# A second probability tile per head turned by VectorE through DRAM, in a two-layer attention and MLP kernel

## The edit

Two tiles of each head (2 and 3) take the way through DRAM, and TensorE transposes tiles 0 and 1 only. There are two buffers of VectorE's transposes and two landing places. The data lands where the remainder will stand, and the remainder is made in place from a contiguous high part. To have it contiguous, all transposes of the probabilities write in the column order that the DMA leaves, and the two evictions of the head's output put the columns back. The loads from DRAM now wait until the output bank of the head before has been evicted (`taken["o"]`). Both remainders stand in GpSimd's order between the second and the third normalisation. Both VectorE transposes stand after the fourth, ahead of the projection that is followed by PV of tile 2. In the opening, matmuls on `ones` (IDLE) are put in, and one load of x is split later.

```diff
+TURNED = 2
 def opening_order():
     return [
-        ("CTS", 0), ("CTS", 1), ("XS", 0, 0, 2), *k0, *k1, e0[0], e0[1], ("XS", 0, 1, 0), e0[2], r0[0], e0[3], r0[1],
-        ("ST", 0, 0), r0[2], e1[0], r0[3], ("ST", 0, 1), e1[1], ("ST", 0, 2), e1[2], ("ST", 0, 3), r1[0], e1[3],
-        *r1[1:],
+        ("IDLE", 14), ("CTS", 0), ("CTS", 1), ("XS", 0, 0, 2), *k0, *k1, e0[0], e0[1], e0[2], r0[0], e0[3], r0[1],
+        ("ST", 0, 0), r0[2], e1[0], r0[3], ("XS", 0, 1, 0), ("ST", 0, 1), e1[1], ("IDLE", 2), ("ST", 0, 2), e1[2], ("IDLE", 3),
+        ("ST", 0, 3), r1[0], e1[3], *r1[1:], ("IDLE", 6),
     ]
 # first_layers_order
+    idle = [("IDLE", 4)] if first else []
-        *at[0], ("XP", 0), *opening, ...
+        at[0][0], at[0][1], *idle, at[0][2], at[0][3], ("XP", 0), *opening, ...
-        ... ("V", 1, 0), ("TZ", 0),
+        ... ("V", 1, 0), ("TZ", 0, 0), ("TZ", 0, 1),
 # head
-    t, v = [("T", b, h, j) for j in range(NT - 1)], [("PV", b, h, j, odd) for j in range(NT)]
+    t, v = [("T", b, h, j) for j in range(NT - TURNED)], [("PV", b, h, j, odd) for j in range(NT)]
-    tz = [("TZ", ahead[1])] if turn else []
-    mid = [v[2], *g2] if g1 else [*g2, v[2]]
-    return [t[0], s[0], t[1], s[1], *g0, v[0], t[2], n[0], s[2], *g1, v[1], n[1], s[3], ("TD",), n[2], *mid, n[3],
-            *g3, *tz, *g4, v[3], *g5]
+    tz = [("TZ", ahead[1], q) for q in range(TURNED)] if turn else []
+    return [t[0], s[0], t[1], s[1], *g0, v[0], n[0], s[2], *g1, v[1], n[1], ("TD", 0), s[3], ("TD", 1), n[2], *g2, n[3], *tz,
+            *g3, v[2], *g4, v[3], *g5]
 # SyncE
-                sp.wait_ge(turn_done, n + 1)
-                sp.dma_start(blocks[k]..., turned...).then_inc(turn_stored, 16)
-                sp.wait_ge(turn_stored, n * 16 + 32)
-                sp.wait_ge(turn_split, n + 1)
-                sp.dma_start(across..., blocks[k]...).then_inc(turn_landed, 16)
+                for q in range(TURNED):
+                    sp.wait_ge(turn_done, turns * TURNED + (q + 1))
+                    sp.dma_start(blocks[k][q]..., turned[q]).then_inc(turn_stored[q], 16)
+                sp.wait_ge(taken["o"], heads + 1)
+                for q in range(TURNED):
+                    sp.wait_ge(turn_stored[q], turns * 16 + 32)
+                    sp.dma_start(across[q][1]..., blocks[k][q]...).then_inc(turn_landed[q], 16)
 # GpSimd
-                        pool.tensor_tensor(p_last[1].rearrange("p (i a r) -> p a i r", i=NT, a=4),
-                                           across.rearrange("p (a i r) -> p a i r", a=4, i=NT),
-                                           p_last[0].bitcast(F32).rearrange("p (i a r) -> p a i r", i=NT, a=4),
-                                           ALU.subtract).then_inc(turn_split, 1)
+                        hi, lo = across[e[1]]
+                        pool.tensor_tensor(lo, lo.bitcast(F32), hi.bitcast(F32), ALU.subtract).then_inc(turn_split, 1)
 # TensorE
-            pe.wait_ge(ident_done, 4)
+            pe.wait_ge(ident_done, 2)
+            def turn4(n, src):
+                dst = tr_ps[n % 2][:, :].rearrange("p (a i r) -> p i a r", a=4, i=NT)
+                for i in range(NT):
+                    last = nc.tensor.transpose(dst[:, i], src(i), ident[:, :])
+                last.then_inc(full["t"], 1)
+                    if op == "IDLE":
+                        for k in range(e[1]):
+                            nc.tensor.matmul(bank[6][:, 0:P], ones[:, :], ones[:, :], start=True, stop=True)
+                    elif op == "CTS":
+                        if pair == 0:
+                            pe.wait_ge(ident_done, 4)
 # ScalarE
+                        nc.scalar.activation(hi, lo.bitcast(F32), ACT.Copy).then_inc(hi_done, 1)
-                        nc.scalar.activation(o_t[0][:, e[1], e[2]], o_ps[:, :], ACT.Copy).then_inc(hi_done, 1)
+                        nc.scalar.activation(by_quarter(o_t[0][:, e[1], e[2]]), o_ps[:, :].rearrange("p (a i r) -> p a i r", a=4, i=NT),
+                                             ACT.Copy).then_inc(hi_done, 1)
 # VectorE
+                        src = prob[:, u, :, j * P:(j + 1) * P].rearrange("p i (r c) -> p c i r", c=4)
+                        V.transpose(turned[q].rearrange("p (c i r) -> p c i r", c=4, i=NT), src)\
+                            .then_inc(turn_done, 1)
-                        low(part(o_t, e[1], e[2]), o_ps[:, :], at["hi"], taken["o"])
+                        low([by_quarter(v) for v in part(o_t, e[1], e[2])],
+                            o_ps[:, :].rearrange("p (a i r) -> p a i r", a=4, i=NT), at["hi"], taken["o"])
```

More of the change, by code:

```diff
@@ L42 @@
 MIN_START = 3.4e38
-AREA = 96 * 256
+AREA, MLP_END = 96 * 256, 80 * 256
 def tiles(op, *ix, n=NT):
@@ L100, in first_layers_order @@
     return [
-        *at[0], ("XP", 0), *opening, xm[0][0], st[0][0], xm[0][1], *summed, at[1][0], at[1][1], st[0][1], xm[0][2], *ternary[0:1],
+        at[0][0], at[0][1], *idle, at[0][2], at[0][3], ("XP", 0), *opening, xm[0][0], st[0][0], xm[0][1], *summed, at[1][0], at[1][1], st[0][1], xm[0][2], *ternary[0:1],
         at[1][2], at[1][3], st[0][2], *ternary[1:2], *before, xm[0][3], st[0][3], ("LN", 0), *behind, xm[1][0],
@@ L107, in first_layers_order @@
         ("Q", 0, 0), ("LN", 1), ("V", 0, 0), s[0][0][0], s[0][0][1], ("Q", 0, 1), ("V", 0, 1), xt[1][0], n[0][0][0], s[0][0][2], xt[1][1],
-        n[0][0][1], s[0][0][3], xt[1][2], n[0][0][2], n[0][0][3], xt[1][3], ("V", 1, 0), ("TZ", 0),
+        n[0][0][1], s[0][0][3], xt[1][2], n[0][0][2], n[0][0][3], xt[1][3], ("V", 1, 0), ("TZ", 0, 0), ("TZ", 0, 1),
     ]
@@ L188 @@
 MOVES = {
-    "MASK": {"step": 1}, "LN": {"xn": NT}, "XP": {"xp": NT}, "BIAS": {"biased": 1},
+    "IDLE": {}, "MASK": {"step": 1}, "LN": {"xn": NT}, "XP": {"xp": NT}, "BIAS": {"biased": 1},
     "W0_ABS": {"total": 1}, "W0_SUM": {"pj": 1, "step": 2}, "TERNARY": {"step": 1, "tern": 1},
@@ L197 @@
     "GU": {"gu": 1, "sg": 1, "ab": 1}, "KEEP": {"kept": NR, "step": 7}, "HALVES": {"hi": NR, "hs": NR},
-    "DN": {"yf": 1}, "TZ": {"tz": 1, "zw": 16}, "TD": {"hi": 1, "zr": 16, "td": 1},
+    "DN": {"yf": 1},
 }
@@ L211, in moves @@
         return {"step": (1, 3)[e[2] - 1]}
+    if e[0] == "TZ":
+        return {"tz": 1, f"zw{e[2]}": 16}
+    if e[0] == "TD":
+        return {"hi": 1, "td": 1, f"zr{e[1]}": 16}
     if e[0] == "CTS":
@@ L281, in build @@
             pass
-        with nc.sbuf_tensor("turned", [P, 4, S // 4], F32) as turned:
+        with nc.sbuf_tensor("turned0", [P, S], F32) as turned0:
             pass
@@ L307, in build @@
         w0 = sb("w0", [P, KD, D], F32R)
+        with nc.sbuf_tensor("turned_at", [P, MLP_END - S], F32R), nc.sbuf_tensor("turned1", [P, S], F32) as turned1:
+            pass
         area = sb("area", [P, AREA], F32R)
@@ L323, in half_views @@
             return out, at + 2 * n
-        mlp_end = 80 * 256
+        mlp_end = MLP_END
         ctx_t, at = half_views(mlp_end, 2, KC, S)
@@ L343, in build @@
         wq, at = half_views(at, KD, HPG * DH)
-        p_last, at = half_views(at, S)
-        across = area[:, at:at + S].bitcast(F32)
-        assert at + S <= mlp_end
+        across = []
+        for q in range(TURNED):
+            halves, at = half_views(at, S)
+            across.append(halves)
+        turned = [turned0[:, :], turned1[:, :]]
+        assert at <= mlp_end - S
         v_s = [v_all[:, :, k] for k in range(2)]
@@ L373, in build @@
                  "yf": (6, 7, 4, 5)}
-        blocks = [nc.dram_tensor(f"blocks{k}", (4, P, P), F32, kind="Internal").ap() for k in range(2)]
+        blocks = [[nc.dram_tensor(f"blocks{k}{q}", (4, P, P), F32, kind="Internal").ap() for q in range(TURNED)] for k in range(2)]
         def sem(name):
@@ L393, in build @@
         stored = [sem("stored0"), sem("stored1")]
-        turn_done, turn_stored, turn_landed, turn_split = (sem(f"turn_{k}") for k in ("done", "stored", "landed", "split"))
+        turn_done, turn_split = sem("turn_done"), sem("turn_split")
+        turn_stored, turn_landed = ([sem(f"turn_{k}{q}") for q in range(TURNED)] for k in ("stored", "landed"))
         setup_landed, bqk_landed = sem("setup_landed"), sem("bqk_landed")
@@ L442, in part, with by_quarter @@
             return [v[(slice(None), *ix)] for v in halves]
+        def by_quarter(v):
+            return v.rearrange("p (i a r) -> p a i r", i=NT, a=4)
         def stand(eng):
@@ L491, in turn_blocks @@
             def turn_blocks(pair, k, n):
-                n = n + pair * TURNS
-                sp.wait_ge(turn_done, n + 1)
-                stand(sp)
-                sp.dma_start(blocks[k].rearrange("a (m c) n -> (a m) (c n)", c=4), turned.rearrange("p c n -> p (c n)"))\
-                    .then_inc(turn_stored, 16)
-                sp.wait_ge(turn_stored, n * 16 + 32)
-                sp.wait_ge(turn_split, n + 1)
-                stand(sp)
-                sp.dma_start(across.rearrange("q (a n) -> q a n", a=4), blocks[k].rearrange("a q n -> q a n"))\
```

(48 more changed lines are left out.)

## The program it belongs to

```python
x = x + xattn0(layernorm(x), ctx)      # energy = q k^T of the context, softmax, applied to x
x = x + ffn0(layernorm(x))             # ternary 512 x 512 weight, bias
x = x + xattn1(layernorm(x), ctx, mask)
x = x + ffn1(layernorm(x))             # silu(gate) * up, two of four kept, down; inner size 2048

# xattn1: 16 query heads of 128, 8 key/value heads
q = (text @ Wq) ; k = (ctx @ Wk) ; v = (ctx @ Wv)      # k, v shared by two query heads
scores = einsum('bhtd,bhsd->bhts', q, k) / sqrt(128)
attn = softmax(where(mask, scores, -inf))
out = einsum('bhts,bhsd->bhtd', attn, v).transpose(...) @ Wo
```

## The kernel as it stood

| | before |
|---|---|
| time, median of 3 | 1588.55 us |
| profiled execution: its time / its span | 1588.67 us / 1586.5 us |
| TensorE matmuls, busy (share) | 1551.8 us (98%), 7426 instructions |
| VectorE / ScalarE / GpSimd, busy | 950.8 us (60%) / 770.7 us (49%) / 676.5 us (43%) |
| mean granted TensorE clock | 0.998 |
| transposes of probabilities on TensorE (L718 from prob) | 864, 129.7 us busy |
| chain that ended last | TensorE 87%, VectorE 5%, ScalarE 3%, GpSimd 2% |
| DMA `blocks<-turned` | 56 issues, 256 KB, median 2.0 us to landing |
| DMA `area<-blocks` | 56 issues, 256 KB, median 2.8 us to landing |

### Profiler output for the unedited kernel

How to read it: one execution, slowest core, us unless ns; L and a number is a source line. 1 busy time by engine, 2 the same in 40 slices (tenths; PEclk the granted TensorE clock), 3 DMA queues, 4 the chain that set the end, 5 groups by cost and what they waited for, 6 DMA issues and landing times.

```text
span 1586.5 us, 22764 instructions
## 1 busy us (share of the span) xinstructions
PE 1551.8 (98%) x7426; PEld 1271.8 (80%) x7426; DVE 950.8 (60%) x2014; ACT 770.7 (49%) x1480; POOL 676.5 (43%) x625
## 2 busy tenths in 40 slices
PE   6999999999999999999999999999999999999998
PEld 5877888788888788888877788888888878888886
DVE  6866666566666564445577666666666565535534
ACT  6566555555555532332346655555555554432321
POOL 4534534444443363442445444443442441742632
PEclk9999999999999999999999999999999999999999
DMA  4012212211211120220230122212221110210201
GB/s 177 36 44 77 70 42 76 71 63 40 70 54 40 54 80 0 80 65 15 79 141 17 49 69 70 70 40 64 76 69 40 40 67 27 80 54 26 67 0 53
DMA packets 57705, 93.40 MB, mean 59 GB/s; under 512 B 3856, under 2 KB 33040, under 8 KB 57488
## 3 DMA queue, kind: packets, MB, share of 16 engines
q1 hardware_dynamic: 57328, 90.98, 17.4%
q10 hardware_dynamic: 288, 1.31, 0.2%
HBM read 73.40 MB, written 18.87 MB: 58 GB/s over the span
## 4 chain that ended last, share of the span: by engine, by line
PE 87%; DVE 5%; ACT 3%; POOL 2%; issue 2%; DMA 0%; POOLq 0%; DVEq 0%; ACTq 0%
PE bank L699 59%; PE bank L837 11%; PE bank L874 10%; PE bank L718 7%; PE bank L796 1%; ACT xn L961 1%; DVE area L1032 1%; POOL x L629 1%; DVE xn L1190 1%; POOL prob L641 0%; DVE prob L1124 0%; POOL area L663 0%; ACT prob L918 0%; DMA prob<-in_L_xattn_Wqk 0%; ACT area L936 0%
## 5 line engine op out<-in xcount | busy, mean ns | idle before, releaser
L699 PE MATMUL bank<-xt,area 128*128 128x512 f32 x2304 | 538.3, 390 | 1.8 <-DVE prob L1168 1.4
L699 PE MATMUL bank<-area 128*128 128x512 f32 (+1 forms) x2160 | 532.0, 380 | 4.0 <-DVE area L1032 1.4
L699 PEld LDWEIGHTS bank<-xt,area 128*128 128x128 f32 x2304 | 431.0, 188 | 92.5 <-DVE prob L1168 2.2
L699 PEld LDWEIGHTS bank<-area 128*128 128x128 f32 x2160 | 368.3, 189 | 66.0 <-DVE area L1032 2.3
L641 POOL TENSOR_SCALAR prob<-prob,srec,any_valid 128x512 f32<-128x512 f32 x256 | 195.5, 770 | 406.2 <-DVE srec L1134 406.2
L652 POOL TENSOR_TENSOR area<-raw,area 128x512 fp32r<-128x512 f32 (+2 forms) x136 | 221.7, 1638 | 162.6 <-ACT area L998 161.9
L1032 DVE TENSOR_TENSOR area<-bank,area 128x512 fp32r<-128x512 f32 x312 | 211.4, 682 | 125.9 <-ACT area L936 95.5
L918 ACT ACTIVATE prob<-prob,smin 128x512 f32<-128x512 f32 x256 | 184.9, 722 | 130.6 <-DVE smin L1124 130.5
L837 PE MATMUL bank<-area,v_all 128*128 128x512 f32 x768 | 222.4, 399 | 4.7 <-DVE area L1032 4.6
L663 POOL TENSOR_TENSOR area<-prob,area 128x512 fp32r<-128x512 f32 x64 | 110.7, 1764 | 237.9 <-ACT area L1013 237.9
L1168 DVE TENSOR_TENSOR prob<-bank,xn 128x512 f32<-128x512 f32 x64 | 44.3, 692 | 255.3 <-ACT xn L1002 252.8
(11 more groups left out here) (82 smaller groups left out, 1254.2 us busy)
## 6 DMA issues: line engine op xcount, KB each, us to landing
raw<-in_L_ffn_w_gate_up SPq DMA_DIRECT2D x32, 512.0 KB, 3.5
blocks<-turned SPq DMA_DIRECT2D x56, 256.0 KB, 2.0
area<-blocks SPq DMA_DIRECT2D x56, 256.0 KB, 2.8
raw<-in_L_xattn_Wqk SPq DMA_DIRECT2D x16, 640.0 KB, 3.8
raw<-in_L_xattn_Wo SPq DMA_DIRECT2D x16, 512.0 KB, 3.5
raw<-in_L_ffn_w_down SPq DMA_DIRECT2D x16, 512.0 KB, 3.7
raw<-in_x_cols SPq DMA_DIRECT2D x8, 512.0 KB, 6.4
x<-in_x SPq DMA_DIRECT2D x4, 1024.0 KB, 8.0
```

The costliest lines, as they stand in the source:

```text
L699: last = nc.tensor.matmul(dst, w, m, start=(k, i) == (0, 0), stop=(k, i) == (len(pairs) - 1, 2))
```

## On the chip

The edit cost 1.6% of the run time.

The changed kernel takes 1613.16 us (median of 4, 1612.82 to 1614.53) against 1588.19 us before: a ratio of 1.016, with an interval of 1.0145 to 1.0175. It is 25 us slower; 1566 was forecast.

What follows compares the result with a forecast made beforehand. TensorE was taken to bound the stretch where the change acts, busy for 98% of the span. 1588.5 - 24.6 (transposes) - 2.5 (opening) + 4.5 (new waits) = 1565.9, say 1566 us, range 1559 to 1578.

Steps and rivals of the forecast that it cites:

- The transposes taken off TensorE: One group of four fp32 transposes removed from TensorE per turned tile, 0.44 us each over 56 turns: 24.6 us less.
- The opening: TensorE between 25 and 35 us: of 3.4 us lost to a low clock, fillers and new order regain about 2.5.
- The new waits: Waits added per head by the extra VectorE transpose and GpSimd remainder: 0.08 us each, 4.5 us in all.
- The loop fits, with some slack: From output eviction through loads, casts, remainders, normalisations to next head's transposes: some 11 us, against heads of 12 to 13.6.
- The strongest way to the other side: Output-to-normalisation route does not fit; each head waits 0.6 us, 34 us in all: 1595 us. Slower by over 0.2%: 0.06.
- the ring through GpSimd: Route from output to load to GpSimd to normalisation; if it does not fit, heads wait 0.6 us for normalised tiles.

## Looking back

### Why the prediction was wrong

The main cause of the 25 us: the second tile lengthens one chain at the seam of two heads, and the change puts the query remainder at the end of that chain. The chain is: two remainders on GpSimd (2.55 us), the last two normalisations (1.52 us), two VectorE transposes (2.09 us), then the query remainder that the next head's first scores need. TensorE waited 40.0 us for that remainder, at 33 places; the kernel before had no such wait. Three changes each take a large part away. With the pair of transposes behind the query projection alone the kernel took 1591.8 us. With the second transpose shortened to a quarter it took 1588.5 us. With the second GpSimd remainder shortened to a quarter it took 1582.8 us. These gains overlap and are not to be added. Taking the first two together gave 1568.2 us.

The chain closes on itself: the new scores are read by VectorE behind that work, and their exponentials and normalisations lead to the next head's pair. The chain of work that ended last shows that this loop, and not TensorE, set the pace in many heads. Of the 43 us between 329 and 372 us, TensorE's pieces in it made up all before, 3 us in the changed kernel, 12 us with the pair behind the projection, 16.5 us with the short second transpose, 28 us with the short second remainder, and 37 us with the first two together. One head took 14.8 us round that loop and 13.8 us before.

Point by point:

- **The transposes taken off TensorE, 56 x 0.44 = 24.6 us: right in size as far as the runs show, though never seen in full.** With the pair behind the projection and the second transpose short, TensorE does the same matmuls as in the change and the kernel took 1568.2 us. Prediction without new waits, with the measured opening: 1588.2 - 24.6 - 3.9 = 1559.7 us.
- **The opening, 2.5 us: 3.9 us measured, and mostly by another way.** The first turn started at 93.7 us and not at 97.6. The prediction took the whole gain from the clock, and counted the low clock over ten us although TensorE was busy for only 3.15 of the first five. But the transposes that started at 25.6 us before started at 22.8 us after: 2.8 us had been won ahead of the stretch with the low clock. Before, they had waited 2.45 us for normalisations that GpSimd began at 22.5 us, behind the remainder of a load of x (20.1 to 22.5 us); after, with that load split later, it began them at 18.0 us. The clock gave less: the next 24 matmuls took 5.7 us in place of 7.3, at a granted clock that rose from 0.63 and 0.69 to 1.00 between 25 and 35 us. Before, TensorE had idled for 2.45 and 1.30 us ahead of its transposes at 25.6 and 28.2 us; after, filler matmuls stood in most of these gaps. The Trainium skill, page "TensorE: Matmul & The Clock Gate", Part 1, says that the engine's default after idling is 1.2 GHz and that activity releases 2.4 GHz. The trace agrees. The fillers and the later load were not tried one by one.
- **The new waits, 0.08 us per head, 4.5 us in all: this is the step that failed.** What the kernel lost beyond its two gains came to 1613.2 - 1559.7 = 53.5 us, nearly 1 us per head. Of this, 42.4 us stand in the trace as more idle time of TensorE between the first and the last head. About 5 us more are the clock: it fell three times, each time at a wait of 2.0 to 2.2 us for the query remainder, and 5.1 us of it were lost where the kernel before had it in full.
- **"The loop fits, with some slack", from sums of durations against a head of 12 to 13.6 us: this was the wrong loop, and only a sum.** The loop that was added up goes through the loads from DRAM, and it did fit: the casts on ScalarE waited 1.9 us in all for the loads. The one that did not goes through the scores, the exponentials, GpSimd's remainders and normalisations, the pair and the query remainder. A sum also does not say whether each result is there when its reader wants it. The prediction did name the right victim: the 2.2 us of VectorE in one piece could delay the query remainder and the eviction behind it. It gave this no figure of its own. The rows allowed one. The pair cannot start before the fourth normalisation, which in the trace of before ended at 340.8 us, when the projection's last matmul was still to end at 341.7. The rest of that seam, before (start us, us, engine, line, operation):

```profile
341.70 0.60 ACT L972 ACTIVATE area<-bank 128x512 fp32r<-128x512 f32 x1 [3.10 <-PE bank L699]
...
342.33 0.69 DVE L1111 SCALAR_TENSOR_TENSOR area<-bank,area 128x512 fp32r<-128x512 f32 x1 [2.59 <-ACT area L972]
...
343.55 0.60 PE L718 MATMUL bank<-ident,prob 128*128 128x128 f32 x4
...
343.90 0.94 PE L699 MATMUL bank<-area 128*128 128x512 f32 x3
```

Adding 1.30 us for the second remainder and 2.2 us for the pair gives 344.3 us before the query remainder (L1111) can start, and its own 0.69 us brings it to 345.0. The next head's first scores started at 343.90. That is a wait of about 1 us at this seam, visible beforehand as an estimate from these rows.

- **The strongest way to the other side, 1595 us, was the ring through GpSimd.** It was half of the mechanism: GpSimd's later normalisation delays the pair (VectorE waited 156.8 us for it). TensorE, however, waited for VectorE, and the first transposes of a head hardly waited (2.1 us in all, as before).

What the order explains: with the pair behind the projection the kernel took 21.4 us less, and 1591.8 - 1559.7 = 32.1 us were left. There the second transpose delays the work behind it: the head output's remainder, an eviction and the first tile's remainder. TensorE waited 27.6 us for the last of them, 47 times, and shortening the second transpose to a quarter took 23.6 us of the 32.1 away. VectorE was busy for only 61% of the span; the 1.08 us had no free place at the seam, in either of the two orders tried.

GpSimd's order was no mistake of the change: with both remainders moved behind the fourth normalisation the kernel took 1632.7 us, as the product with the values then waited 49.1 us for the remainders.

What stays open: with one tile turned, and the new order, column order, load rule and opening kept, the kernel took 1597.1 us, 8.9 us more than before although the opening gave 3.9. About 5 us of the 13 fit the place of the transpose ahead of the projection (the kernel before with that alone: 1592.8 us). The other 8 were not taken apart. Some 3 us of them may be the clock, which in the profiled execution fell in stretches near 120 and 810 us (3.4 us in all). The new column order, the later loads and the place of the third transpose and of the third product with the values were not tried one by one. The last 8.5 us between 1568.2 and 1559.7 may hold the same, which was not tried either; TensorE still waited 8.1 us there for the first tile's remainder, against 4.6 before.

### What to carry to other kernels

Work moved off the busiest engine is paid for where it lands, at the moment when it lands: an engine at 61% can have no free microsecond at the seam that counts. Before moving work, take the trace's start and end times at that seam, put the added durations in front of each operation that the busiest engine reads next, and compare with the time at which it is read. Do this for every loop that closes from one head to the next, not only for the one that the new work lengthens by name. An in-order engine should not wait for a late producer (here the fourth normalisation) ahead of something that is ready and urgent.

### What was not expected of the hardware

- This VectorE transpose of fp32 took longer per element than a subtraction. The full tile (512 elements per partition) took 1.083 us and a quarter of it (128) 0.352 us at the least, which makes some 1.9 ns per element. A subtraction over the same 512 elements took 0.685 us in all, so at most 1.34 ns per element. The Trainium skill, page "Vector Engine (DVE) Microarchitecture Reference", section 3.8, says that the transpose array is pipelined to sustain one element per cycle per lane. The two durations here neither bear this out nor refute it: the transpose reads its source with a step of four elements (`(r c) -> c i r`, c=4), and no run has it with its source read in order.
- A wait of 2 us can cost TensorE its clock as well. At three of the four longest waits for the query remainder, 2.0 to 2.2 us each, the granted clock of stretches of 5 us fell to between 0.66 and 0.93, a mean of its two levels of 1.2 and 2.4 GHz; together 5.1 us were lost. In the kernel with the short second remainder the executions follow it: 1579.5 us at a mean granted clock of 1.000, 1585.6 us at 0.995.
- 0.83 us less on GpSimd per head (the short second remainder took 0.46 us, the full one 1.30) made the kernel 30.4 us faster, 0.54 us per head over 56 heads. 0.73 us less on VectorE (the short second transpose) made it 24.7 us faster, 0.44 us per head. In this order more than half of what each engine saves at the seam reaches the time.
